# A quarter of the input turned by VectorE and a DRAM scratch instead of TensorE transposes, in a long-convolution kernel with state handed from chunk to chunk

**Profile.** How to read it: one execution, slowest core, us unless ns; L and a number is a source line. 1 busy time by engine, 2 the same in 40 slices (tenths; PEclk the granted TensorE clock), 3 DMA queues, 4 the chain that set the end, 5 groups by cost and what they waited for, 6 DMA issues and landing times.

```text
span 1638.2 us, 48043 instructions
## 1 busy us (share of the span) xinstructions
PE 1608.4 (98%) x12804; PEld 1569.7 (96%) x12804; DVE 1290.7 (79%) x3353; ACT 1343.7 (82%) x3601; POOL 1374.3 (84%) x2951
## 2 busy tenths in 40 slices
PE   4999999999999999999999999999999999999998
PEld 3999999999999999999999999999999999999998
DVE  8787778878788878788787878787787877787775
ACT  4888888888888888888888888888888888888886
POOL 4888888888888888888888888888889888888884
PEclk8999999999999999999999999999999999999999
DMA  2455555555555555455555555554555555455554
GB/s 97 151 184 199 196 180 200 186 198 176 205 193 186 190 194 200 176 201 189 194 179 203 195 182 195 190 199 176 202 192 189 189 196 199 176 201 187 196 184 161
DMA packets 81186, 306.60 MB, mean 187 GB/s; under 512 B 10897, under 2 KB 48402, under 8 KB 48530
## 3 DMA queue, kind: packets, MB, share of 16 engines
q1 hardware_dynamic: 81170, 306.42, 53.0%
HBM read 167.90 MB, written 138.48 MB: 187 GB/s over the span
## 4 chain that ended last, share of the span: by engine, by line
PE 95%; DVE 2%; issue 1%; POOL 0%; ACT 0%; SPq 0%; DMA 0%; POOLq 0%; DVEq 0%; ACTq 0%
PE ps_y L1078 60%; PE ps_split L1104 14%; PE ps_new L1078 11%; PE ps_old L1078 8%; PE ps_mat L1097 2%; PE ps_mat L1098 1%; ACT state_rotated L648 0%; DVE toeplitz_proj_k L877 0%; POOL state_f L482 0%; DVE state_scaled L986 0%; DVE red L772 0%; DVE dve_prod L275 0%; DVE state_scaled L973 0%; DMA d_in<-in_L_cond_D 0%; DVE u1lo L877 0%
## 5 line engine op out<-in xcount | busy, mean ns | idle before, releaser
L648 ACT ACTIVATE state_rotated<-state_f,lam 64x128 f32<-64x128 f32 x1536 | 614.7, 400 | 41.3
L1001 DVE COPY_PREDICATED x<-mask,ps_y 128x512 f32<-128x512 uint8 x508 | 374.6, 737 | 247.3 <-issue 247.2
L1078 PE MATMUL ps_y<-readout,state 128*128 128x256 f32 x2688 | 417.4, 286 | 4.8 <-POOL state L495 4.4
L1078 PEld LDWEIGHTS ps_y<-readout,state 128*128 128x128 f32 x2688 | 370.2, 189 | 16.0 <-POOL state L495 5.4
L275 POOL TENSOR_TENSOR prod<-tab 128x256 f32<-128x256 f32 x508 | 323.7, 643 | 13.5 <-DVE readout_real L881 13.3
L1104 PE MATMUL ps_split<-ident,x 128*128 128x128 f32 x2040 | 293.3, 277 | 0.5 <-DVE u0lo L939 0.5
L482 POOL TENSOR_TENSOR state_f<-state_scaled,state_rotated 128x128 f32<-128x128 f32 x384 | 179.6, 468 | 124.3 <-DVE state_scaled L973 85.7
L489 POOL TENSOR_TENSOR state_f<-state_scaled,state_rotated 128x128 f32<-128x128 f32 x384 | 184.8, 481 | 101.8 <-ACT state_rotated L648 92.3
L501 POOL TENSOR_TENSOR state<-state_f,state 128x128 fp32r<-128x128 f32 x512 | 238.3, 465 | 1.8 <-ACT state L686 1.7
L1104 PEld LDWEIGHTS ps_split<-ident,x 128*128 128x128 f32 x2040 | 223.8, 142 | 1.1 <-issue 1.0
L1078 PE MATMUL ps_y<-toeplitz_proj_k,u0hi 128*128 128x256 f32 (+1 forms) x1024 | 186.9, 275 | 1.7 <-DVE x L996 1.7
(11 more groups left out here) (179 smaller groups left out, 3818.2 us busy)
## 6 DMA issues: line engine op xcount, KB each, us to landing
x<-in_x SPq DMA_DIRECT2D x128, 1024.0 KB, 5.3
out<-x SPq DMA_DIRECT2D x127, 1024.0 KB, 4.3
toeplitz_proj_k<-k_pad SPq DMA_DIRECT2D x256, 128.0 KB, 4.4
k_pad<-toeplitz_proj_k SPq DMA_DIRECT2D x128, 32.0 KB, 2.0
out<-x SPq DMA_DIRECT2D x1, 640.0 KB, 5.2
out<-x SPq DMA_DIRECT2D x3, 128.0 KB, 1.7
c_in<-in_L_cond_C SPq DMA_DIRECT2D x1, 64.0 KB
k_pad<-zero SPq DMA_DIRECT2D x1, 64.0 KB, 9.9
```

Of the source, the lines that this page charges most:

```text
L648: eng.activation(Zr[half, p, :], SF[other, src, :], ACT.Copy, scale=lam[other, r, 1:2]).then_inc(rotated, 1)
L1001: ins = eng.copy_predicated(both_, mask[:, d, :, :], bank[:, :].rearrange("p (h n) -> p h n", h=2))
L1078: ins = eng.matmul(dst, lhs[i == 2], rhs[i == 1], start=first and i == 0, stop=i == 2, skip_group_check=True)
```

**Old kernel.**

| | before |
|---|---|
| timed runs, median (lowest to highest) | 1644.14 us (1641.04 to 1645.03) |
| profiled execution: time, span | 1639.97 us, 1638.2 us |
| TensorE matmul busy | 1608.4 us (98%) |
| VectorE busy | 1290.7 us (79%) |
| ScalarE busy | 1343.7 us (82%) |
| GpSimd busy | 1374.3 us (84%) |
| DMA packets' time, share of 16 engines' span | 53.0% |
| chain that ended last, PE's share | 95% |
| of it the transposes of x (ps_split, L1104) | 14% |

**Computes.**

```python
u_m = u * mask[:, None, :]
K = 2.0 * jnp.einsum('hn,hnl->hl', Cs, jnp.exp(dtA[:, :, None] * arange(length))).real
y = irfft(rfft(u_m, n=2 * L) * rfft(K, n=2 * L))[..., :L]     # a causal convolution
out = x + (y + u_m * D[:, None]) * mask[:, None, :]           # u is x
```

**Patch.** The last four of the sixteen 128x128 blocks of a channel are no longer turned on TensorE. VectorE transposes them in 32x32 blocks inside SBUF, SyncE writes the result to a DRAM scratch, waits for that write, and loads it back with the 32x32 blocks in their places by four DMAs; ScalarE and VectorE split it from there. The first old chunk's state is formed whole on VectorE from half-sized operations. The low part of the readout moves from VectorE to GpSimd. Orders within the steps change on all engines: the projection of the new channel stands behind the third chunk's direct products, the old one last, and GpSimd's powers late.

```diff
+        x_turned = sb("x_turned", [P, 4, 4, P // 4])
+        x_blocks = sb("x_blocks", [P, 2, 4, P])
+        blocks = nc.dram_tensor("blocks", [2, P, 4 * P], F32, kind="Internal")
...
 @block.sync
+            def move_blocks(k, i):
+                eng.wait_ge(blocks_turned, k + 2)
+                eng.dma_start(blocks[i, :, :], x_turned[:, :, :, :].rearrange("p j c b -> p (j c b)")).then_inc(blocks_written, 16)
+                eng.wait_ge(blocks_written, k * 16 + 32)
+                rows = blocks[i, :, :].rearrange("(i t) (j n) -> j t i n", i=4, j=4)
+                for j in range(4):
+                    eng.dma_start(x_blocks[j * P // 4:(j + 1) * P // 4, i, :, :], rows[j]).then_inc(blocks_loaded[i], 16)
...
                     eng.wait_ge(written, k * 16 + PAD_WRITES)
                     eng.dma_start(x_all[:, r, :], channel_of(x, k + 3)).then_inc(x_loaded[r], 16)
+                if exists(k, 2):
+                    move_blocks(k, u % 2)
                 if exists(k, 3):
-                    store_k(r, group_no(k, 4))
+                    store_k(r, group_no(k, MATRICES))
...
 @block.gpsimd
+                def readout_lo():
+                    if exists(k, 3):
+                        if first(k):
+                            eng.wait_ge(q_split, 2)
+                        eng.wait_ge(q_hi, k + 4)
+                        eng.tensor_tensor(Q[:, r3, 1, 0:NQ], Qf[:, r3 % 2, 0:NQ], Q[:, r3, 0, 0:NQ].bitcast(F32),
+                                          ALU.subtract).then_inc(q_split, 1)
...
-                old_sum(0)
...
 @block.scalar
+                def blocks_high():
+                    if exists(k, 1) and not first(k):
+                        eng.wait_ge(blocks_loaded[(u + 1) % 2], (quad_of(q) * 2 + u // 2) * 64 + 64)
+                        eng.activation(U[(u + 1) % UNROLL][0][:, 12:16, :].rearrange("p c (i b) -> p i c b", i=4),
+                                       x_blocks[:, (u + 1) % 2, :, :].rearrange("p i (c b) -> p i c b", c=4),
+                                       ACT.Copy).then_inc(blocks_hi, 1)
...
-                old_rotation(0)
...
-                input_hi(3)
...
 @block.vector
+                def old_first():
+                    if has(k, 0, True):
+                        eng.wait_ge(old_scaled, old_no(k, 0) + 1)
+                        for half, other in ((slice(0, N), slice(N, P)), (slice(N, P), slice(0, N))):
+                            ins = eng.scalar_tensor_tensor(SF[half, place(0, True), :], SF[other, place(3, False), :], lam[other, u, 1:2],
+                                                           ps_old[half, 0:P], ALU.mult, ALU.add)
+                        ins.then_inc(old_next, 1)
...
+                def turn_blocks():
+                    if exists(k, 2):
+                        r = (u + 2) % UNROLL
+                        eng.wait_ge(x_loaded[r], 16 if first(k) else (quad_of(q) + (u >= 2)) * 16 + 16)
+                        if not first(k):
+                            eng.wait_ge(blocks_written, k * 16 + 16)
+                        eng.transpose(x_turned[:, :, :, :].rearrange("p j c b -> p c j b"),
+                                      x_all[:, r, L - 4 * P:L].rearrange("p (c j t) -> p c j t", c=4, j=4)).then_inc(blocks_turned, 1)
+
+                def blocks_lo():
+                    if exists(k, 1) and not first(k):
+                        hi, lo = (U[(u + 1) % UNROLL][i][:, 12:16, :].rearrange("p c (i b) -> p i c b", i=4) for i in range(2))
+                        eng.wait_ge(blocks_hi, k + 1)
+                        eng.tensor_tensor(lo, x_blocks[:, (u + 1) % 2, :, :].rearrange("p i (c b) -> p i c b", c=4),
+                                          hi.bitcast(F32), ALU.subtract).then_inc(blocks_split, 1)
...
                 next_decays(slice(0, UNROLL - 1))
+                old_scale(0)
                 first_state()
-                old_scale(0)
-                tables(0)
+                old_first()
+                input_lo(0)
+                turn_blocks()
                 new_scale(1)
...
-                readout_lo()
...
+                tables(3)
+                blocks_lo()
+                input_lo(2)
+                output(2)
+                output(3)
...
                 matrices_lo()
...
 @block.tensor
                 inputs(2)
-                project_new()
                 old_from_state(1)
                 new_from_state(1)
                 old_direct(2)
                 new_direct(2)
-                inputs(3)
+                project_new()
                 matrices()
                 old_direct(3)
+                new_direct(3)
                 old_from_state(2)
                 new_from_state(2)
-                new_direct(3)
-                project_old()
                 old_from_state(3)
                 new_from_state(3)
+                project_old()
```

More of the change, by code:

```diff
@@ L40 @@
 NQ = CH + 1
-PRO_GROUPS = 6
+PRO_GROUPS = 5
 SPLIT_CREDIT = 2
+PE_GROUPS = 3
+MATRICES = 3
 PAR_DTA = 2
@@ L176, in build @@
         hi_done = sem("hi_done")
+        blocks_loaded = [sem(f"blocks_loaded{i}") for i in range(2)]
+        blocks_turned = sem("blocks_turned")
+        blocks_written = sem("blocks_written")
+        blocks_hi = sem("blocks_hi")
+        blocks_split = sem("blocks_split")
         first_turned = sem("first_turned")
@@ L211, in exists @@
             return not isinstance(k, int) or k + lead < H
-        MATRICES_0, INPUTS_1, MATRICES_1 = 0, 1, 5
+        MATRICES_0, INPUTS_1, MATRICES_1 = 0, 1, 4
         first_banks = (ps_split[0], ps_split[1], ps_y[1], ps_new[1])
@@ L230, in new_state_no, with rotated_no @@
             return k * 4 + (4 + d)
+        def rotated_no(k, d):
+            return k * 2 + (d - 1)
         def place(d, old):
@@ L240, in group_no, with split_bank @@
         def group_no(k, g):
-            return k * 5 + (PRO_GROUPS + 1 + g)
+            return k * (PE_GROUPS + 1) + (PRO_GROUPS + 1 + g)
+        def split_bank(u, g):
+            return ps_split[(PE_GROUPS * (u + 1) + g) % 2]
         def quad_of(q):
@@ L386, in stage_products @@
                     eng.wait_ge(tables_live, quad)
-                    eng.wait_ge(trig_ready, quad * 7 + 7)
                     eng.wait_ge(mag_ready, quad + 1)
+                eng.wait_ge(trig_ready, quad * 7 + (6 + i))
                 products(eng, tab_next, i).then_inc(staged, 1)
@@ L463, in readout_part @@
                             eng.wait_ge(q_split, k + 2)
+                            eng.wait_ge(k_split, k + 2)
                             readout_sum(k + 3, r3)
@@ L470, in powers_part @@
                         if i == 0:
-                            eng.wait_ge(splits, (MATRICES_1 if first(k) else group_no(k - 1, 4)) + (SPLIT_CREDIT + 1))
+                            eng.wait_ge(splits, (MATRICES_1 if first(k) else group_no(k - 1, MATRICES)) + (SPLIT_CREDIT + 1))
                         if i < 2:
@@ L480, in old_sum @@
                         eng.wait_ge(old_scaled, old_no(k, d) + 1)
-                        eng.wait_ge(old_rotated, old_no(k, d) * 2 + 2)
+                        eng.wait_ge(old_rotated, rotated_no(k, d) * 2 + 2)
                         eng.tensor_tensor(SF[:, p, :], Tr[:, p, :], Zr[:, p, :], ALU.add).then_inc(old_next, 1)
@@ L530, in step @@
                 readout_part(3)
+                old_lo(0)
                 new_sum(1)
-                old_lo(0)
-                old_sum(1)
-                tables(1)
                 if u == 0 and q is not None:
                     next_tables(q + 1)
+                old_sum(1)
+                tables(0)
+                readout_lo()
                 new_sum(2)
+                tables(1)
+                old_sum(2)
                 new_lo(1)
+                old_lo(1)
+                new_lo(2)
+                tables(2)
+                old_lo(2)
                 powers_part(0)
[L540 to L543, removed]
+                powers_part(1)
                 new_sum(3)
-                old_lo(2)
-                powers_part(1)
                 powers_part(2)
@@ L590, in cosines @@
                     cos(0, re, low)
+                elif part == 1:
+                    cos(0, every, high)
                 else:
                     cos(1, im, low)
-                    cos(0, every, high)
             eng.wait_ge(consts_ready, 6)
@@ L630, in _ @@
             sines(1)
-            cosines(0, 0)
-            cosines(0, 1)
+            for part in range(3):
+                cosines(0, part)
             q_hi_of(0, 0)
@@ L637, in _ @@
             q_hi_of(1, 1)
-            for g in range(2, 4):
-                split_hi(INPUTS_1 + g, ps_split[g % 2], u_hi(g, 1))
+            split_hi(INPUTS_1 + 2, ps_split[0], u_hi(2, 1))
             split_hi(MATRICES_1, ps_mat, TPK[:, 1, 0, CH:])
@@ L651, in old_rotation @@
                     if has(k, d, True):
[L652 to L656, removed]
+                        eng.wait_ge(old_next, old_no(k, d - 1) + 1)
```

(107 more changed lines are left out.)

**Effect.** The edit cost 13.1% of the run time.

The changed kernel takes 1860.38 us, the median of 4 runs (1855.79 to 1863.36), against 1644.59 us, now the median of 4 runs, for the kernel before: a ratio of 1.131 (95% interval 1.128 to 1.135). It is 216 us slower, 1.70 us for each of 127 channels.

A forecast was written before the change was run, and what follows sets the result against it. TensorE bounded the kernel before, at 12.45 us a channel; afterwards SyncE's loop would, at about 13.6 us. The extra 1.15 us, 127 times, is 146 us, from 1638 to about 1780; predicted 1775 us, range 1595 to 1840.

The forecast's parts named there:

- TensorE loses 510 transposes worth 57 us: On TensorE: dropping 510 transposes of x at 0.11 us each leaves it needing 57 us less, 1587 us alone.
- SyncE's loop had 6.5 us to spare and the round trip overfills it: In SyncE's loop: some 6.5 us were waiting; the dependent scratch round trip makes the loop 1.15 us longer than the old channel.
- the term of 6.0 us from the issue of x to the scratch write's landing: On SyncE: the scratch write stands behind the load of x, which lands after 5.3 us; with its bytes, 6.0 us.
- The other terms: In SyncE's loop: four block loads 2.3 us, kernel's store 0.6, output store 4.5 to land, slightly more behind the block loads.
- The way to the other side: Scratch write shares queues with x, lands in 3 us; loop under 11 us, about 1595 us; chance of faster 0.27.
- VectorE and GpSimd trade work of similar size and do not decide it: On VectorE and GpSimd: the work they exchange is of similar size and does not set the time; no size in us given.
- the 1587 estimated for TensorE alone: On TensorE: the whole kernel's time if TensorE alone set it after the cut, 1587 us, about 12.0 us a channel.

**Why the prediction was wrong in size, though right in direction and in its main mechanism.**

The main cause of the measured 216 us: SyncE now writes the turned blocks to a DRAM scratch behind the 1 MB load of x, waits for that write, and only then issues the block loads, the kernel's store and the output store, on which the next load of x waits. This serial loop takes 14.3 us a channel in the mean, where TensorE needed 12.45, and TensorE stood waiting for x for 200 us of the changed kernel. Adding that round trip alone to the kernel before gave 1850 us (one run) against 1643; taking only its wait out of the changed kernel gave 1676 us instead of 1860.

- **TensorE loses 510 transposes worth 57 us: right as a cut of its work, worth nothing in the time.** The changed kernel has 508 TensorE instructions fewer, but it waits for x (200 us in all, 91 of them between 400 and 1200 us).
- **SyncE's loop had 6.5 us to spare and the round trip overfills it: right.** SyncE's wait for the matrices, 395 us of 800 before, is gone, and one of 336 us for its own scratch write stands in its place.
- **The failed step is the term of 6.0 us from the issue of x to the scratch write's landing.** It was 6.9 us in the mean of 98 turns of the loop, read from x's issue to the first block load. The estimate took x's landing of 5.3 us and added 0.7 for a quarter of its bytes; no row gave this 0.7, and a quarter of 5.3 us would have been 1.3. The write is also issued 0.4 us behind x, and its own median from issue to landing was 6.3 us; and x itself, with the write on its heels, landed after 6.0 us instead of 5.3.
- **The other terms, by the same 98 turns:** four block loads take 1.9 us up to the kernel's store (2.3 forecast), the kernel's store 0.8 (0.6), and the output store up to the next load of x 4.6 (4.5, and slightly more). The loop's mean was 14.3 us, against the 13.6 forecast. The failed term alone, 0.9 us too small and paid 127 times, is worth some 116 us, and the block loads, set too high, took back some 55 of them. Together the loop came out 0.66 us too short; 127 times that is 84 us, which is the distance from the 1775 us forecast to 1860 (the forecast's own sum, 1638 and 146 us, gives 1784). The whole kernel lost 1.70 us a channel against 1.15, and the range had left only 65 us above its centre.
- **The way to the other side, a write that lands in 3 us and a time of about 1595 us: wrong twice.** The write does come behind x; with the write issued just ahead of x it landed in 2.3 us. And the time then was 1693 us, not 1595: 48 us of this stand there without any scratch traffic (1643 us), and 50 come with the traffic, in a profiled execution in which TensorE waited 63 us for x. TensorE's own work is not what binds next.
- **"VectorE and GpSimd trade work of similar size and do not decide it": right of the measured outcome only because SyncE's loop lay above them, and wrong of what lies under it.** With no scratch traffic at all the changed kernel took 1643 us, the same as before, with VectorE's busy time up from 638 to 702 us in 800 and GpSimd's from 687 to 734. Leaving out VectorE's transposes too gave 1624 us. So with the rearranged work nothing of TensorE's 57 us came through, even without the round trip, and VectorE's transposes account for 18 us of that. The traffic adds some 31 us, and the wait some 180.

What stays open: the 37 us between 1624 us and the 1587 estimated for TensorE alone, a time that no run here reached. The chain that ended last there is 35% issue (time in which the engine waited for nothing that the profile shows), 33% VectorE, 18% GpSimd and 10% TensorE; which of the new orders (the projection behind the third chunk, the low part of the readout on GpSimd, the first old state on VectorE) holds them was not tried. How the traffic costs its 31 us wasn't separated either. With traffic and without the wait TensorE waited 28 us for x, without traffic not at all, which fits, but whether x's later landing (6.3 us after its issue instead of 5.4) or a later issue makes this wait was not tried.

**What to carry to other kernels.**

When a change adds a dependent DMA round trip to an engine that issues every transfer in program order, draw that engine's loop from the timeline, issue to landing to next issue, and price the new transfer from what stands ahead of it in the queue, not from its bytes: here 2.3 or 6.3 us for the same 256 KB. Put a small transfer that someone waits for ahead of a large one (1693 us against 1860 here), and put the wait late. The Trainium skill ("DMA: Bandwidth & Descriptors", section "Rules for kernel authors") advises to issue a DMA early and wait for it late. The runs agree: with block loads that wait only for the write of the step before, the kernel was some 180 us faster. An engine at 98% says what binds today; before crediting it with a gain, see whether the engines at 79 to 84%, which take over its work, can follow.

**What the runs showed of the hardware that was not expected.**

TensorE's granted clock fell in the middle of the kernel, after an idle stretch of 2.5 us. Stretches of the changed kernel (from and to in us, length, busy us and instructions of PE, PEld, DVE, ACT and POOL, clock, DMA share, GB/s):

```profile
800.00:811.00 11.00, 11.00 (x87) 10.41 (x86) 9.72 (x24) 8.72 (x25) 10.62 (x23) 1.00 0.71 223
811.00:813.50 2.50, 0.04 (x1) 0.00 (x0) 1.50 (x5) 0.00 (x0) 1.93 (x3) 1.00 0.46 184
813.50:814.70 1.20, 1.17 (x11) 1.18 (x12) 0.00 (x0) 0.48 (x1) 0.00 (x0) 1.00 0.01 5
...
816.00:817.90 1.90, 1.90 (x11) 1.90 (x11) 0.66 (x4) 1.80 (x6) 1.05 (x4) 0.50 0.49 157
817.90:821.00 3.10, 3.10 (x28) 3.10 (x28) 3.04 (x9) 2.76 (x9) 1.75 (x3) 0.95 0.76 298
```

While waiting for x, TensorE stood still from 811.0 to 813.5 us. It came back at the full clock (1.00, which is 2.4 GHz), fell to 0.50 (1.2 GHz) about 1.2 us later, and was back near the full clock from 817.9 us. Another idle stretch, of 2.0 us before 841.8 us, was followed by 0.54 and 0.50 from 842 to 845 us. SyncE's loop, which set the time, holds no work of TensorE (its share of the chain is 2%), so no part of the 216 us has been shown to come from the clock.

The load of x landed later with data behind it: 5.4 us after its issue (median) in the kernel without scratch traffic, 6.0 us with the scratch write right behind it, and 6.3 us with the write and the four block loads right behind it, as also with the write just ahead and the block loads behind.
